# The layout of a histogram's one-hot rows: pairs of edge columns inside, instead of all edges innermost

## The diff under test

In the one-hot buffers a step's 42 columns are no longer the innermost run, with a stride of 42 elements from digit to digit. They are now 21 pairs; within a pair the two columns alternate, and the digits follow each other at a stride of 2 elements (4 bytes). The tile of digit values shrinks from 64 x 42 to 64 x 2 elements and is broadcast over the pairs. The comparisons have as many elements as before, and the matmuls the same shapes and order.

```diff
-        oh_lo = early(EP, 2 * HCH * LO).rearrange("p (b v t) -> p b v t", b=2, v=LO)
-        oh_hi = early(EP + 2 * HCH * LO, 2 * HCH * HI).rearrange("p (b v t) -> p b v t", b=2, v=HI)
+        oh_lo = early(EP, 2 * HCH * LO).rearrange("p (b m v s) -> p b m v s", b=2, v=LO, s=2)
+        oh_hi = early(EP + 2 * HCH * LO, 2 * HCH * HI).rearrange("p (b m v s) -> p b m v s", b=2, v=HI, s=2)
         o = EP + 2 * HCH * (LO + HI)
-        digit_of = early(o, HCH * LO).rearrange("p (v t) -> p v t", v=LO)
-        o += HCH * LO
+        digit_of = early(o, 2 * LO).rearrange("p (v s) -> p v s", s=2)
+        o += 2 * LO
...
-                nc.gpsimd.iota(digit_of, [[1, LO], [0, HCH]], base=0, channel_multiplier=0,
+                nc.gpsimd.iota(digit_of, [[1, LO], [0, 2]], base=0, channel_multiplier=0,
...
                 def hist(t0, b):
                     for oh, digit, size in ((oh_lo, dst_lo, LO), (oh_hi, dst_hi, HI)):
-                        last = nc.vector.tensor_tensor(oh[:, b], digit_of[:, 0:size], digit[:, bass.ds(t0, HCH)]
-                                                       .unsqueeze(1).broadcast_to([P, size, HCH]), ALU.is_equal)
+                        own = digit[:, bass.ds(t0, HCH)].rearrange("p (m s) -> p m s", s=2)
+                        last = nc.vector.tensor_tensor(
+                            oh[:, b], digit_of[:, 0:size].unsqueeze(1).broadcast_to([P, HCH // 2, size, 2]),
+                            own.unsqueeze(2).broadcast_to([P, HCH // 2, size, 2]), ALU.is_equal)
                     last.then_inc(s_hist_oh, 1)
...
                         for t in range(HCH):
-                            last = nc.tensor.matmul(banks[0][0:LO, 0:HI], oh_lo[:, b, :, t], oh_hi[:, b, :, t],
+                            last = nc.tensor.matmul(banks[0][0:LO, 0:HI], oh_lo[:, b, t // 2, :, t % 2], oh_hi[:, b, t // 2, :, t % 2],
                                                     start=False, stop=False)
```

More of the change, by code:

```diff
@@ L75, in gnn_program @@
     assert NP >= N and NP % GCH == 0 and TAIL_CH <= LO and EP >= E + CAP and BLOCKS * P >= N and D == 2 * P
-    assert LTURNS * LDEEP * LT == EPP and LT * BLOCKS <= 512 and EPP % HCH == 0 and HSTEPS % 2 == 0 and NW % UN == 0 and TURNS % 2 == 1 and UN % WDEEP == 0
+    assert LTURNS * LDEEP * LT == EPP and LT * BLOCKS <= 512 and EPP % HCH == 0 and HCH % 2 == 0 and HSTEPS % 2 == 0 and NW % UN == 0 and TURNS % 2 == 1 and UN % WDEEP == 0
     assert (PAD_DST * NSCALE) ** 2 < 65504 and PAD_DST >= NP and BLOCKS % BQ == 0 and TAIL <= LO and NW * WIN < NP and (BLOCKS - 1) % LNB == 0 and LN_FIRST + 2 * LN_TURNS <= TURNS
```

## The computation

```python
h = relu(layernorm(x))
deg = segment_sum(ones, dst)               # the histogram of dst
dinv = where(deg > 0, deg ** -0.5, 0)
norm = dinv[src] * dinv[dst]
for l in range(5):
    edge = concat([attr[:, 3:] @ ew1[l], attr[:, 0:3] @ ew2[l]])
    agg = segment_sum(norm[:, None] * (h[src] + edge), dst)
    h = relu(concat([h, agg]) @ mlp_w[l] + mlp_b[l])
    h = batchnorm(h) * bn_g[l] + bn_b[l];  h = relu(h) if l != 4
out = x + h
```

## Baseline

| | before |
|---|---|
| measured time, median of 3 | 1289.02 us |
| span of the profiled execution | 1289.1 us |
| PE busy | 1153.4 us (89%) |
| DVE busy | 598.3 us (46%) |
| L515, matmuls of the histogram | x420, mean 308 ns |
| L364, comparisons of the histogram | x20, 1224 to 1561 ns, first start 13.6 us, last 58.9 us |
| granted TensorE clock, 24 to 67 us | 1.00 of full speed |
| DMA in 24 to 67 us | 226 GB/s |

### Its profile

One profiled execution on the slowest core, in us unless ns is written; L12 is line 12 of the kernel. 1 busy time (PEld: TensorE's weight loads), 2 busy tenths in 40 slices (PEclk: granted clock), 3 DMA queues, 4 the chain that ended last, 5 costly groups with the idle time before them and its releaser, 6 DMA issues.

```text
span 1289.1 us, 22443 instructions
## 1 busy us (share of the span) xinstructions
PE 1153.4 (89%) x7626; PEld 641.0 (50%) x7626; DVE 598.3 (46%) x1360; ACT 318.5 (25%) x688; POOL 101.8 (8%) x151
## 2 busy tenths in 40 slices
PE   4968488888879999979999989999799998999995
PEld 4958444444445544446444455444464444644444
DVE  6669589999975211155211273111551113721115
ACT  0000057777765200023000141000230001410001
POOL 3001233333310000000000000000000000000000
PEclk9999999999888999989999989999899999999997
DMA  7490141111120000000000000000000000000006
GB/s 283 194 2 32 47 115 13 14 14 13 13 22 25 9 8 13 11 10 17 16 8 8 9 8 24 8 16 8 9 16 16 8 8 17 0 8 15 9 8 200
DMA packets 61432, 41.27 MB, mean 32 GB/s; under 512 B 43333, under 2 KB 55649, under 8 KB 60512
## 3 DMA queue, kind: packets, MB, share of 16 engines
q1 hardware_dynamic: 61408, 40.99, 13.0%
HBM read 35.28 MB, written 5.70 MB: 32 GB/s over the span
## 4 chain that ended last, share of the span: by engine, by line
PE 64%; DVE 3%; DMA 1%; ACT 1%; issue 1%; DVEq 0%
PE bank L1281 42%; PE bank L1268 8%; PE bank L1250 7%; PE bank L1293 6%; DMA work<-dst_factor_dram 1%; DVE countsT L1141 1%; DVE work L1074 0%; DVE work L1034 0%; PE bank L1231 0%; ACT hs L1155 0%; ACT hT L1162 0%; DVE hT L1133 0%; DVE stats L1084 0%; DVE small L1114 0%; ACT hT L1191 0%
## 5 line engine op out<-in xcount | busy, mean ns | idle before, releaser
L1281 PE MATMUL bank<-countsT,hs 128*128 (+1 forms) x3000 | 559.1, 348 | 0.0
L1281 PEld LDWEIGHTS bank<-countsT,hs 128*128 128x128 f16 x3000 | 259.5, 98 | 295.0
L1074 DVE TENSOR_TENSOR work<-bank,work 128x512 f32<-128x512 f32 (+1 forms) x70 | 43.6, 623 | 465.8 <-PE bank L1281 448.8
L1191 ACT ACTIVATE hT<-work,small 128x512 f32 (+2 forms) x70 | 46.8, 668 | 609.2 <-DVE work L1079 609.2
L747 PE MATMUL bank<-work,hT 128*128 128x450 f16 x522 | 149.9, 399 | 51.9 <-DVE work L699 45.9
L699 DVE TENSOR_SCALAR work<-iota_row,work 128x450 f16<-128x450 f16 x522 | 166.2, 391 | 5.0 <-PE bank L756 3.7
L1250 PE MATMUL bank<-work,hT 128*128 128x256 f16 (+1 forms) x750 | 108.8, 287 | 27.8 <-DVE hT L1044 27.8
L1268 PE MATMUL bank<-countsT,hs 128*128 128x512 f16 x500 | 127.6, 381 | 0.0
L1250 PEld LDWEIGHTS bank<-work,hT 128*128 128x128 f16 (+1 forms) x750 | 75.9, 103 | 67.8 <-DVE hT L1044 31.2
L833 ACT CAST countsT<-bank 128x450 f32 (+1 forms) x174 | 90.8, 536 | 54.0 <-PE bank L756 49.5
L747 PEld LDWEIGHTS bank<-work,hT 128*128 128x128 f16 x522 | 60.4, 149 | 72.9 <-issue 24.9
(11 more groups left out here) (160 smaller groups left out, 654.9 us busy)
## 6 DMA issues: line engine op xcount, KB each, us to landing
countsT<-src_lane_dram SPq DMA_DIRECT2D x7, 1920.0 KB, 19.6
work<-dst_factor_dram SPq DMA_DIRECT2D x30, 256.0 KB, 3.1
hs<-in_x SPq DMA_DIRECT2D x1, 3072.0 KB
work<-edge_table SPq DMA_DIRECT2D x174, 16.5 KB, 1.7
work<-in_L_gnn_mlp_w SPq DMA_DIRECT2D x5, 512.0 KB, 4.0
countsT<-in_x SPq DMA_DIRECT2D x4, 640.0 KB, 6.6
out<-countsT SPq DMA_DIRECT2D x4, 640.0 KB
edge_table<-countsT SPq DMA_DIRECT2D x7, 330.0 KB, 2.2
```

What stands on the lines that cost most here:

```text
L1191: nc.scalar.activation(hT3[:, h, bass.ds(c * CH, width(c))], summed[:, h, 0:width(c)], ACT.Relu, bias=bias_now[:, h:h + 1]).then_inc(s_rel ...
L1281: last = nc.tensor.matmul(banks[h][:, 0:w], hs4[:, i, s, h * P:(h + 1) * P], countsT[:, bass.ds(c * CH + i * NP, w)], start=(i == 0 and s ...
```

## Expected

TensorE was taken to bound the histogram from 16 to 67 us, at 121 ns a matmul. At 67 ns all later work would move by 18.4 us: 1289.0 - 18.4 = 1270.6 us; predicted 1271 us, range 1266 to 1281.

## Measured

Change in run time: -1.6%.

The changed kernel takes 1268.44 us (median of four runs, 1265.09 to 1269.07) against 1288.18 us for the kernel before in the same comparison: a ratio of 0.9836, 95% interval 0.9818 to 0.9854. The span of the profiled execution is 1267.2 us.

The account below looks back on a forecast made before the run.

Parts of the forecast that it names:

- The stride: Histogram matmuls: both operands' 84-byte stride held responsible for 121 ns each; the change makes it 4 bytes.
- 67 ns from the lookup matmuls: Histogram: new matmuls take the lookups' pace, 420 x 67 ns = 28 us, from 16.4 to about 44.5 us.
- Off the path: Start of the kernel: the iota on GpSimd gets shorter, off the path; no gain counted.
- VectorE's rate: Histogram comparisons: an inner run of 2 keeps the rate; ten steps of 2.70 us are 27 us.
- the strongest way to a slower kernel: Histogram: run of 2 halves VectorE's rate, ten steps of 5.3 us, time about 1296 us; slower overall given 0.07.
- The chain of VectorE's work up to the copy of the counts: Behind the histogram: VectorE's 9.3 us of work stays; the copy moves from 69.34 to about 51 us.
- the broadcasts of the source codes: Before the lookups: the broadcasts they need end before 50 us, so they don't block.
- the 18.4 us forecast: Behind the histogram: all later work moves 18.4 us earlier, the first lookup from 75.5 to 57 us.

## Afterwards

### Why the prediction was right on the time, and where its steps missed

**The main cause.** The old layout made TensorE touch a new 16-byte line for every column of both operands, the 64 weight columns and the 49 moving ones. A pair of weight load and matmul then took 121 ns. With 4 bytes from digit to digit it takes 58 ns, VectorE (2.70 us a step) becomes the bound, and the ten steps take 26.7 in place of 46.4 us. That is 19.7 of the 22.25 us that VectorE is ahead when it leaves the histogram. The granted clock was 1.00 in the histogram of both. Other strides show the cause: with 28 bytes between digits the pace was 119 ns and the kernel did not get faster (ratio 0.9989, 0.9972 to 1.0006); with 12 bytes, which put 64 columns on 48 lines, it was 90 ns and the ratio 0.9905.

**The stride was right as the cause; the reason given for the new pace was wrong.** The prediction took 67 ns from the lookup matmuls, whose weights have a large stride, as if strided weights cost little. With the new layout for the moving operand alone, the histogram stayed at 120 ns a pair and the kernel at 1289.9 us (1289.05 us before): the strided weights alone hold the old pace. With the new layout for the weights alone it was 107 ns and 1285.4 us. Most of the gain needs both together. The lookups were the wrong likeness, because they load exactly 128 columns: when the histogram's loads were widened from 64 to 128 columns at the same 84 bytes, the pace fell from 120 to 66 ns and the kernel took 1276.7 us (1292.6 us before, in that comparison). The 67 ns came near the new pace by luck.

**The pace itself was mis-sized, and with it the bound.** The prediction counted 67 ns a pair, which would have kept TensorE just ahead as the bound (2.8 against 2.7 us a step). It measured 58 ns, TensorE waits 0.2 to 0.3 us before each step, and VectorE sets the time. That is worth 1.3 us over ten steps. What sets the 58 ns that are left no run here shows.

**"Off the path" was wrong for the iota on GpSimd.** The prediction put the shortening of the iota that writes the digit values at nothing. It gave 2.5 us. No instruction of VectorE waits for the iota by a semaphore at that time (TensorE's opening matmul does, at 6.76 us, and the first comparison only checks for it at 13.6 us). But VectorE's mask of the source indices lasted 2.58 us beside the iota of 3.54 us, and 0.38 us where the iota of 0.84 us had ended before it. With an iota that took 15.06 us in the changed kernel, the mask took 14.36 us, and the first comparison started at 25.05 in place of 11.11 us. The Trainium skill (Advanced Engine Details and Errata, section VectorE Performance Modes, Mode Summary) says that VectorE's second port to SBUF is shared with GpSimd, and that two-port instructions of VectorE and GpSimd's block each other. The traces agree for one direction, GpSimd holding VectorE up, with these pairs of numbers; which ports an operation uses they do not show.

**VectorE's rate was right.** The comparisons were expected to keep their rate with an inner run of 2 elements; they took 1558 and 1224 ns, as with a run of 42. The loss of that rate was the strongest way to a slower kernel, and it did not come.

**What lies behind the histogram moved as forecast.** The chain of VectorE's work up to the copy of the counts stayed at 9.3 us, and the broadcasts of the source codes did not hold the lookups back: these begin 22.25 us earlier, 3.9 us more than the 18.4 us forecast (2.5 us of iota and 1.3 us of pace). At the end the medians differ by 19.7 us and the profiled spans by 21.9 us. Part of that spread lies in stages that the change doesn't touch. From the first lookup to the flag that ends the edge preparation, eight kernels took 70.1 to 73.4 us (before 72.6, after 70.1). From the flag to the end they took 1140.0 to 1143.8 us, the shortest at mean granted clocks of 0.965 to 0.967, the longest (the changed kernel's) at 0.961; the same layout with the long iota had 1140.0 us at 0.965. So it is partly luck that the forecast of 1271 us came so close to 1268.4 us: its gain was 3.9 us too small up to the first lookup, and 2.5 us of that are missing from the difference of the medians. Why the later stages differ by these few us is not shown.

### What to carry to other kernels

When matmuls are short, read the strides of both operands: count the 16-byte lines that each touches. Mending one alone gave 1 or 14 of the 63 ns that both gave. Where the layout must stay, widening the weights from 64 to 128 columns brought the pace from 120 to 66 ns at the same stride. Let a few columns that one comparison writes alternate innermost, two f16 elements here, so that TensorE's stride falls to 4 bytes while VectorE keeps its rate (1558 ns for 2688 elements in both layouts). Before an operation of GpSimd is called off the path, look at what VectorE's operations last beside it, not only at who waits for it.

### What the runs showed of the hardware that was not expected

- A strided weight load of 64 columns is slower than one of 128 at the same stride: 120 against 66 ns a pair.
- The prices of the weights' and the moving operand's strides do not add, as if the two reads overlapped: 120 ns with strided weights, 107 ns with a strided moving operand, 121 ns with both.
- An iota of 2688 elements took 3.54 us with an inner run of 42 elements and 15.06 us as 21 x 64 x 2. VectorE's mask, 0.38 us long behind the short iota, started 0.93 us after that long iota and ended only 0.23 us after its end.
